# Cross-attention: q and k parts stacked for one spreading product, denominators inverted on 128 partitions

### What does this kernel compute?

```python
def _L0_xattn_ref(x1, x2, Wq, bq, Wk, bk, Wv, bv):   # x1, x2: (32, 64, 256)
    H, D_MODEL, D_HEAD = 8, 64, 8
    x1t, x2t = swapaxes(x1, 1, 2), swapaxes(x2, 1, 2)    # 256 rows of 64
    q, k, v = proj(x1t, Wq, bq), proj(x2t, Wk, bk), proj(x2t, Wv, bv)   # (32, 8, 256, 8)
    attn = softmax(einsum('bhqd,bhkd->bhqk', q, k) / sqrt(8))           # 256 x 256 per head
    out = einsum('bhqk,bhkd->bhqd', attn, v)
    ...
x = _layernorm(x + _L0_attn_ref(x, ...))
x = _layernorm(x + _L0_xattn_ref(x, ctx_2048, ...))
...
```

### What was edited?

The high and low parts of q and k are put into one tile `parts`: for each half of the partitions (one sequence) its high part lies on its own 64 partitions, and its low part on the other 64. One spreading product with a matching one-hot matrix then replaces two. ScalarE writes the high part in two instructions of 64 partitions, GpSimd the low part likewise. The denominators, which lie on 4 partitions of `os_` with 256 elements each, are sent by a DMA to 128 partitions of 8 elements, inverted there by VectorE, and a second DMA writes them back into the same rows before `to_channels`; the product of `normalize` then reads the gathered inverses. `os_` has four buffers in place of two. The lags and the order of the calls on each engine are changed.

```diff
+        parts = sb("parts", [P, 2, 2, 2, D], bf16)
-        os_ = sb("os", [P, 2, D])
+        os_ = sb("os", [P, 4, D])
-        rden = sb("rden", [P, 2, D])
+        den, rden = sb("den", [P, 4, DQ]), sb("rden", [P, 4, DQ])      # DQ = HALF * D // P
...
+        den_rows = lambda u: os_[DC:P:STRIP, u % 4, :]
...
+            def compact(u):
+                if inside(u):
+                    sp.wait_ge(s["os_ready"], u + 1)
+                    sp.dma_start(den[:, u % 4, :], den_rows(u)).then_inc(den_ld[u % 2], 16)
+            def expand(u):
+                if inside(u):
+                    sp.wait_ge(s["inverted"], u + 1)
+                    wait_past(sp, s["gathered"], u - 1)
+                    sp.dma_start(den_rows(u), rden[:, u % 4, :]).then_inc(inv_ld[u % 2], 16)
+            for u in range(UNITS + 1):
+                compact(u)
+                expand(u - 1)
...
             def spread(u):
                     for k in range(2):
-                        for h, part in enumerate((hi, lo)):
-                            ins = nc.tensor.matmul(projp[:, k * D:(k + 1) * D], scatter[:, k, h, j, :], part[:, t % 2, k, :],
-                                                   start=(h == 0), stop=(h == 1))
+                        ins = nc.tensor.matmul(projp[:, k * D:(k + 1) * D], scatter[:, k, j, :], parts[:, t % 2, j // 2, k, :],
+                                               start=True, stop=True)
...
             def to_channels(u):
-                    pe.wait_ge(s["os_ready"], u + 1)
+                    pe.wait_ge(inv_ld[u % 2], 16 * (u // 2 + 1))
...
             for u in range(UNITS + LAST_LAG):
-                scores(u - 4, 0)
-                scores_t(u - 6, 2)
-                scores(u - 4, 1)
-                scores_t(u - 6, 3)
-                spread(u - 3)
-                max_rows(u - 5)
-                sum_keys(u - 6)
-                scores(u - 4, 2)
-                scores_t(u - 5, 0)
-                scores_t(u - 5, 1)
-                scores(u - 4, 3)
+                scores(u - 5, 0)
+                scores_t(u - 7, 2)
+                scores(u - 5, 1)
+                scores_t(u - 7, 3)
+                max_rows(u - 6)
+                spread(u - 4)
+                scores(u - 5, 2)
+                sum_keys(u - 7)
+                scores(u - 5, 3)
+                scores_t(u - 6, 0)
+                scores_t(u - 6, 1)
                 project(u)
-                to_channels(u - 6)
+                to_channels(u - 9)
...
             def keep_x(n):
-                    nc.scalar.activation(hi[:, t % 2, k, :], src, ACT.Identity, bias=bias_qk[:, k:k + 1], scale=1.0)
+                    for par in range(2):
+                        own = slice(S * par, S * (par + 1))
+                        nc.scalar.activation(parts[own, t % 2, par, k, :], src[own, :], ACT.Identity, bias=bias_qk[own, k:k + 1], scale=1.0)
...
             def low(n):
-                    nc.gpsimd.tensor_tensor(lo[:, t % 2, k, :], xf[:, t % 2, k, :], hi[:, t % 2, k, :], ALU.subtract)\
-                        .then_inc(s["lo_ready"], 1)
+                    for par in range(2):
...
+                        nc.gpsimd.tensor_tensor(parts[other, t % 2, par, k, :], xf[own, t % 2, k, :], parts[own, t % 2, par, k, :],
+                                                ALU.subtract).then_inc(s["lo_ready"], 1)
...
             def invert(u):
                 if inside(u):
-                    t, q = u // 4, u % 4
-                    dve.wait_ge(s["out_read"], t + 1)
-                    c = slice(q * D // 4, (q + 1) * D // 4)
-                    nc.vector.reciprocal(rden[:, t % 2, c], oc[:, t % 2, 1, c]).then_inc(s["inverted"], 1)
+                    dve.wait_ge(den_ld[u % 2], 16 * (u // 2 + 1))
+                    nc.vector.reciprocal(rden[:, u % 4, :], den[:, u % 4, :]).then_inc(s["inverted"], 1)
             def normalize(u):
-                    dve.wait_ge(s["inverted"], 4 * (t + 1))
-                    nc.vector.tensor_tensor(onorm[:, t % 2, :], oc[:, t % 2, 0, :], rden[:, t % 2, :], ALU.mult).then_inc(s["finished"], 1)
+                    dve.wait_ge(s["out_read"], t + 1)
+                    nc.vector.tensor_tensor(onorm[:, t % 2, :], oc[:, t % 2, 0, :], oc[:, t % 2, 1, :], ALU.mult).then_inc(s["finished"], 1)
...
             for u in range(UNITS + LAST_LAG):
-                eps(u - 16)
-                normalize(u - 12)
-                max_high(u - 5)
-                invert(u - 11)
-                max_low(u - 5)
                 keep_v(u - 1)
-                max_head(u - 4, 0)
-                add_max(u - 5)
-                max_head(u - 4, 1)
-                count(u - 14)
-                add_residual(u - 13)
-                merge(u - 14)
-                max_head(u - 4, 2)
-                max_head(u - 4, 3)
+                max_high(u - 6)
+                max_low(u - 6)
+                eps(u - 19)
+                max_head(u - 5, 0)
+                max_head(u - 5, 1)
+                invert(u - 8)
+                normalize(u - 15)
+                add_residual(u - 17)
+                add_max(u - 6)
+                max_head(u - 5, 2)
+                count(u - 17)
                 apply(u - 19)
+                merge(u - 18)
+                max_head(u - 5, 3)
```

More of the change, by code:

```diff
@@ L568 @@
 QT = D // P
+DQ = HALF * D // P
 ROW_M, ROW_1, ROW_2, ROW_3 = 0, 8, 16, 24
+KEPT = 4
+C_LOADS = ((0, 1), (1, TILES))
 KEPT = 4
@@ L580, in cross_operands @@
         ("xbias_qk", [3], f32),
-        ("xscatter", [16 * P // 2], f32),
+        ("xscatter", [8 * P // 2], f32),
         ("xbias_v", [1], f32),
@@ L595, in cross_attention @@
         w_qk, w_v, bias_qk, scatter_w, bias_v, gather = cross.dst
-        scatter = scatter_w[:, :].bitcast(bf16).rearrange("p (k h j n) -> p k h j n", k=2, h=2, j=4)
+        scatter = scatter_w[:, :].bitcast(bf16).rearrange("p (k j n) -> p k j n", k=2, j=4)
         cs = sb("cs", [P, TILES, D])
         xf = sb("xf", [P, 2, 2, D])
-        hi, lo = sb("hi", [P, 2, 2, D], bf16), sb("lo", [P, 2, 2, D], bf16)
+        parts = sb("parts", [P, 2, 2, 2, D], bf16)
         qks = sb("qks", [P, KEPT, 2, D], bf16)
@@ L616, in cross_attention @@
         tp = [pb(f"tp{i}") for i in range(2)]
+        den_ld = [sem(f"den_ld{i}") for i in range(2)]
+        inv_ld = [sem(f"inv_ld{i}") for i in range(2)]
         c_ld = [sem(f"c_ld{i}") for i in range(2)]
         consts = sem("consts")
-        names = ("px_full", "hi_ready", "lo_ready", "sc_full", "qks_ready", "v_full", "v_kept", "s_full", "maxed", "max_split",
+        names = ("px_full", "hi_ready", "lo_ready", "sc_full", "qks_ready", "v_kept", "s_full", "maxed", "max_split",
                  "m_full", "qm_ready", "t_full", "exped", "pv_full", "os_ready", "gathered", "out_read",
-                 "inverted", "finished", "counted", "var_ready", "rstd_ready")
+                 "inverted", "finished", "var_ready", "rstd_ready")
         s = {n: sem(n) for n in names}
@@ L625, in cross_attention @@
         strip = lambda hh: slice(STRIP * hh, STRIP * (hh + 1))
-        LAST_LAG = 19
+        LAST_LAG = 20
         inside = lambda u: 0 <= u < UNITS
+        den_rows = lambda u: os_[DC:P:STRIP, u % 4, :]
         ends = lambda u, period: inside(u) and u % period == period - 1
@@ L661, in project @@
                                                    start=True, stop=True)
-                        ins.then_inc(s["v_full"], 1)
+                        ins.then_inc(s["px_full"], 1)
             def spread(u):
@@ L667, in spread @@
                     t, j = u // 4, u % 4
-                    pe.wait_ge(s["lo_ready"], 2 * (t + 1))
+                    pe.wait_ge(s["lo_ready"], 4 * (t + 1))
                     wait_past(pe, s["qks_ready"], u)
                     for k in range(2):
-                        for h, part in enumerate((hi, lo)):
-                            ins = nc.tensor.matmul(projp[:, k * D:(k + 1) * D], scatter[:, k, h, j, :], part[:, t % 2, k, :],
-                                                   start=(h == 0), stop=(h == 1))
+                        ins = nc.tensor.matmul(projp[:, k * D:(k + 1) * D], scatter[:, k, j, :], parts[:, t % 2, j // 2, k, :],
+                                               start=True, stop=True)
                     ins.then_inc(s["sc_full"], 1)
@@ L725, in to_channels @@
                     t, par, half = u // 4, u // 2 % 2, u % 2
-                    pe.wait_ge(s["os_ready"], u + 1)
+                    pe.wait_ge(inv_ld[u % 2], 16 * (u // 2 + 1))
                     if u % 4 == 0:
                         wait_past(pe, s["out_read"], t)
-                    nc.tensor.matmul(outp[:, par * D:(par + 1) * D], gather[:, par, half, :], os_[:, u % 2, :],
+                    nc.tensor.matmul(outp[:, par * D:(par + 1) * D], gather[:, par, half, :], os_[:, u % 4, :],
                                      start=(half == 0), stop=(half == 1)).then_inc(s["gathered"], 1)
@@ L757, in keep_x @@
                 if inside(n) and k < 2:
```

(50 more changed lines are left out.)

### What did one profiled run look like?

One profiled execution on the slowest core, in us unless ns is written; L12 is line 12 of the kernel. 1 busy time (PEld: TensorE's weight loads), 2 busy tenths in 40 slices (PEclk: granted clock), 3 DMA queues, 4 the chain that ended last, 5 costly groups with the idle time before them and its releaser, 6 DMA issues. The chain is left out here.

```text
span 1217.0 us, 19925 instructions
## 1 busy us (share of the span) xinstructions
PE 1051.8 (86%) x6727; PEld 634.4 (52%) x6742; DVE 808.4 (66%) x1771; ACT 657.2 (54%) x1359; POOL 335.7 (28%) x336
## 2 busy tenths in 40 slices
PE   7999999999997999999997698987889771499986
PEld 3564574574563444444443376764566551255464
DVE  3545536526525889999997477874778847889652
ACT  3433433424654888888886266663444423455422
POOL 2422413313312000110010357673344522222110
PEclk9999999999996999999999699997999955599989
DMA  9200000000002000000000400000000001000000
GB/s 360 122 1 0 0 0 0 0 0 0 1 1 78 2 2 2 2 2 2 1 2 1 143 2 1 1 1 1 1 1 2 1 1 35 17 1 26 26 18 18
DMA packets 8613, 26.63 MB, mean 22 GB/s; under 512 B 1616, under 2 KB 2768, under 8 KB 7888
## 3 DMA queue, kind: packets, MB, share of 16 engines
q1 hardware_dynamic: 8384, 25.25, 5.5%
q10 hardware_dynamic: 144, 0.26, 0.1%
HBM read 23.41 MB, written 2.10 MB: 21 GB/s over the span
## 5 line engine op out<-in xcount | busy, mean ns | idle before, releaser
L845 DVE TENSOR_REDUCE b_nmax<-b_sp 128x2 f32<-128x512 f32 x256 | 169.2, 682 | 25.3 <-PE b_sp L683 25.2
L780 ACT ACTIVATE b_pt<-b_tp 128x512 f32<-128x512 f32 x256 | 141.5, 604 | 8.4 <-PE b_tp L705 8.2
L418 ACT COPY a_rot<-a_proj 64x512 f32<-64x512 f32 x80 | 46.6, 582 | 150.7 <-PE a_proj L315 139.3
L509 DVE TENSOR_TENSOR a_t<-a_proj,a_cosT 128x512 f32<-128x512 f32 x80 | 55.1, 688 | 104.5 <-ACT a_rot L419 104.4
L315 PE MATMUL a_proj<-a_xT,a_wq 128*128 (+1 forms) x256 | 119.6, 606 | 3.1 <-DVE a_t L509 3.1
L357 PE MATMUL a_accp<-a_wo,a_og 128*128 128x256 f32 x512 | 116.5, 382 | 0.0
L480 POOL TENSOR_TENSOR a_qr<-a_t 128x512 f32<-128x512 f32 x64 | 81.2, 1268 | 105.1 <-DVE a_t L510 105.1
L357 PEld LDWEIGHTS a_accp<-a_wo,a_og 128*128 128x128 f32 x512 | 96.2, 190 | 23.6 <-issue 11.6
L1105 POOL TENSOR_TENSOR c_h<-c_h 128x512 f32<-128x512 f32 x64 | 79.7, 1266 | 59.2 <-DVE c_h L1105 57.9
L824 POOL TENSOR_TENSOR b_lo<-b_xf,b_hi 128x256 bf16<-128x256 f32 x32 | 21.5, 672 | 220.3 <-ACT b_xf L762 220.2
L683 PE MATMUL b_sp<-b_qks 32*128 32x256 bf16 x512 | 76.4, 275 | 3.8 <-ACT b_qks L771 0.8
(11 more groups left out here) (241 smaller groups left out, 2256.4 us busy)
## 6 DMA issues: line engine op xcount, KB each, us to landing
w_fw<-in_fw SPq DMA_DIRECT2D x1, 3072.0 KB, 18.7
a_wq<-in_wqT SPq DMA_DIRECT2D x4, 512.0 KB, 8.7
a_wo<-in_woT SPq DMA_DIRECT2D x1, 2048.0 KB, 13.7
X<-in_x SPq DMA_DIRECT2D x1, 2048.0 KB, 19.4
b_cs<-in_ctx SPq DMA_DIRECT2D x1, 1920.0 KB, 7.9
e_v<-in_ctxT SPq DMA_DIRECT2D x6, 256.0 KB, 2.8
out<-X SPq DMA_DIRECT2D x3, 512.0 KB, 3.2
f_zq_in<-in_zq_in SPq DMA_DIRECT2D x1, 1408.0 KB, 7.2
```

Of the source, the lines that this page charges most:

```text
L509: nc.vector.tensor_tensor(t1[:, m % 2, :], proj[n % 3][:, :], cosT[:, :], ALU.mult).then_inc(rope_free, 1)
L780: nc.scalar.activation(pt[:, u % 2, hh, :, :].rearrange("p k n -> p (k n)"), tp[hh % 2][:, :], ACT.Exp, scale=float(DC) ** -0.5).then_inc( ...
L845: nc.vector.tensor_reduce(nmax[:, u % 2, n, :], sp_[n % 2][:, :].rearrange("p (q n) -> p q n", q=QT), AX.X, ALU.max, negate=True).then_inc ...
```

### How long did it take before?

| | us | share of the span |
|---|---|---|
| median of 3 runs | 1213.39 | |
| profiled execution, own time | 1218.79 | |
| its span | 1217.0 | |
| PE busy | 1051.8 | 86% |
| DVE busy | 808.4 | 66% |
| ACT busy | 657.2 | 54% |
| POOL busy | 335.7 | 28% |

### What was expected?

No single engine was taken to bound the kernel, with ACT becoming the tightest at near 4.0 us a unit. 64 units save 11.5 us and the last unit adds 3: 1213.4 - 11.5 + 3 = 1205 us, range 1193 to 1222.

### Faster or slower?

The edit cost 2.7% of the run time.

The kernel after took 1246.71 us (median of 4 runs, 1241.05 to 1247.89), the kernel before 1213.21 us beside it: a ratio of 1.0272, 95% interval 1.0241 to 1.0303. It is 33.5 us slower.

The account below looks back on a forecast made before the run.

Parts of the forecast that it names:

- busy time for a mean unit: Settled stretch: a unit takes about 4.35 us, PE working 4.0, DVE 3.9, ACT 3.8; the rest is engines waiting for each other.
- ScalarE's added instruction: High part written in two instructions on ACT: one more, twice in a tile of four units, 0.18 us more for a unit.
- the old 4.35 us: Time of a unit before the change, taken from 46 reciprocals in 200 us of the trace.
- 4.17 was forecast: Time of a unit after the change: about 4.17 us, 0.18 less; over 64 units 11.5 us.
- the distance of two starts: ACT, high part: one more instruction takes the 0.36 us between two starts.
- the longer lags: PE, before the gathering product: they take the copy of the sums out of its wait; unit expected at about 4.17 us.
- 0.22 us on PE: Two of four spreading products go; their starts lie 0.11 us apart, so a unit loses 0.22 us.
- 0.36 us on DVE: Reciprocal of 64 columns, 0.55 us, becomes one of 8 columns, estimated at 0.19 us: 0.36 us less.
- The rival that was named: Inversion one turn behind the sums: if small pieces take 4 us, DVE waits, unit about 4.5, 1226 us; chance of slower 0.19.
- the 3 us put down for it: Last unit: two DMAs in a row, about 5 us, less some 2 us for four reciprocals: 3 us more.

### Why was the prediction wrong?

**Outcome.** 1205 us was predicted, 8 us faster; 1246.7 us was measured, 33.5 us slower and outside the range of 1193 to 1222. The main cause is the second ScalarE instruction that writes the high part: with one such instruction left out, the changed kernel took 1217.2 us, 29.5 less; with nothing but the split put into the kernel before, that one took 1235.4 us, 22 more, and its profiled execution had a tile of four units of 18.64 us in place of 17.46. About 14 of the 33.5 us are longer units, and 19 are TensorE's clock, which fell to half after the change.

**The step that failed: averages over four units.** The prediction took busy time for a mean unit, put ScalarE's added instruction at 0.18 us of a unit, and found room for it below the old 4.35 us. But ScalarE copies the two projected inputs x of a tile (q's and k's) in two of its four units, and the outputs in one of these. In one unit of each tile ScalarE was already busy 5.22 of 5.30 us before the change, so the added time lengthened it, to 5.90 us; in the other unit of x, which went from 4.31 to 4.82 us, PE's row-maximum product (`max_rows`) waits about 1.03 us for the copy of x, since both use one PSUM bank. With the spreading products put ahead of it that wait was 0.67 us and the unit still 4.82 us, so what counts is when the copy is done. The profile before had it: cut at ScalarE's copies of the sums, it shows units of 4.31, 5.30, 3.80 and 4.05 us. At full clock a tile went from 17.46 to 18.49 us, a mean unit to 4.62 us where 4.17 was forecast.

**The instruction was mis-sized too.** It was put at 0.36 us, the distance of two starts. Keeping one x took 0.71 us before and 1.33 after, so it costs 0.62: the two halves and the next copy start 0.47 us apart, where two whole instructions started 0.36 us apart. The instructions of 64 partitions take 0.467 us, hardly less than those of 128 (0.478). In the Trainium skill, "ScalarE: Activation LUTs", section "What ACT_TABLE_LOAD costs", an activation is priced by the elements of one lane plus a fixed part; the trace agrees: halving the partitions saved about 2%.

**What was not foreseen: the clock.** The prediction let PE's work fall and said nothing of the granted clock. Between 440 and 640 us it was 0.91 on the mean, after 1.00 in the settled stretch before. It fell in the unit in which PE was thinnest, that of the second x, busy 3.42 of 4.82 us at full clock. With eight needless products added in PE's wait in that unit alone the clock stayed full there and the time fell from 1246.7 to 1225.3 us, about 21 us, though PE did more. Some 5.6 us of that were gained at the entry of the stage, where the clock is at half in every kernel and came back at about 384 us in place of 406; why it came back so late is open. PE's longest wait between 440 and 640 us was 1.1 us, and still the granted clock went to 0.50, as between 464 and 470 us. The Trainium skill, "TensorE: Matmul & The Clock Gate", says in "A second HAM failure mode: psum-queue depth-cycling" that short idle moments between groups of products made the clock swing between its two levels in another kernel; this trace agrees. A tile took about 21.0 us where the clock fell and 18.49 where it didn't.

**The order of calls.** The prediction expected the longer lags to take the copy of the sums out of PE's wait before the gathering product. That wait did go (8 times, 3.9 us in 200 before, none on the list after), and the units of x did not shrink for it. With the same operations in the old order of calls the kernel took 1229.5 us, at full clock between 440 and 640 us, its tile still 18.53 us. So the new order did not make the tile longer, but it cost the clock there. It gathers 1.40 us of PE's idle time in the unit of the second x, where the old order has at most 1.00 us in a unit. Which part of the new order does so is open: putting the spreading products ahead of the row maxima again, alone, gave 1243.4 us, with falls as before.

**What the removed work was worth.** With the second high-part instruction left out, all the savings on PE and DVE remained and the tile was 17.24 us, 0.22 less than before (in the tiles with a layer norm, 17.6 us in both), where the prediction's terms, 0.22 us on PE and 0.36 us on DVE for a unit, come to 0.9 and 1.4 us for a tile. Both terms were sized right: the reciprocal took 0.196 us against an estimated 0.19, and the two spreading products left fill 0.38 us, 0.11 us from start to start. But little of it was on the path. The units of x follow ScalarE; the shortest unit went from 3.80 to only 3.76 us, and why no further is not shown.

**The rival that was named** was slow DMAs, 1226 us. The time did go up and its cause was another: in 200 us VectorE waited 0.6 us for a denominator DMA. At the end, from the last copy of the sums to the first product of the next stage, it took 10.64 us where it took 9.37: 1.3 us more, less than the 3 us put down for it.

**The sum.** With needless products in both units that keep x the clock stayed full, the tile stayed at 18.49 us, and the kernel took 1227.4 us: about 14 us of the 33.5 are the longer units, 19 us the fallen clock, and with the instruction gone both nearly go (4 us remain).

### What carries over to other kernels?

In a pipelined loop whose turns differ, cut the busy times at one recurring instruction and cost a change in the turn that it lands in; an engine with room on the mean can be full in one turn of four. Splitting this ScalarE instruction by partitions cost more than a whole one: each half took 0.467 us where the whole took 0.478, and 0.62 us were added. When work is taken off PE, look for the turn in which it is thinnest, and watch the granted clock there.

### What did the hardware show that was not expected?

- Filling PE made the kernel faster: 0.9 us of needless products in each tile of 18.5 us, and 1225.3 us in place of 1246.7.
- Mean load did not tell whether the clock held: with PE busy 166.3 of 200 us in the old order of calls, its idle time spread over the units, it stayed full; with 174.3 of 200 us, and 1.40 us idle in one unit of each tile, it did not.
- Two ScalarE instructions on the two halves of the partitions did not overlap (starts at 456.21 and 456.68, the next instruction at 457.16, each 0.47 us long), while an instruction of the lower half and one of all 128 partitions started 0.36 us apart, at 502.46 and 502.82.
